# ScalarE copies the first transposed tiles; two weight sums of L1 group 1 are built later

**Trace summary.** How to read it: one execution, slowest core, us unless ns; L and a number is a source line. 1 busy time by engine, 2 the same in 40 slices (tenths; PEclk the granted TensorE clock), 3 DMA queues, 4 the chain that set the end, 5 groups by cost and what they waited for, 6 DMA issues and landing times.

```text
span 2844.9 us, 36737 instructions; the slowest of 8 cores (2828.7 to 2844.9 us)
## 1 busy us (share of the span) xinstructions
PE 2704.7 (95%) x13328; PEld 1229.7 (43%) x13328; DVE 978.4 (34%) x1275; ACT 708.5 (25%) x1155; POOL 167.4 (6%) x287
## 2 busy tenths in 40 slices
PE   3989999998999999997999899999999999999998
PEld 1434444433444444433444444444444444444443
DVE  5656666442111111323676533111114211111142
ACT  1444444301321111102555443111110141111110
POOL 0012222200000000001000000000000000000000
PEclk9999999999999999998999999999999999999999
DMA  5445545466012222576110131222237402222255
GB/s 162 149 122 173 175 137 177 150 207 192 30 52 78 75 78 75 149 190 142 61 46 24 53 133 63 78 75 77 78 88 233 153 23 71 75 78 77 76 162 175
DMA packets 133311, 313.88 MB, mean 110 GB/s; under 512 B 15632, under 2 KB 15632, under 8 KB 132624
## 3 DMA queue, kind: packets, MB, share of 16 engines
q1 hardware_dynamic: 98496, 190.39, 23.0%
q0 software_dynamic: 34208, 119.56, 12.6%
q10 hardware_dynamic: 432, 1.57, 0.2%
HBM read 250.65 MB, written 69.21 MB: 112 GB/s over the span
## 4 chain that ended last, share of the span: by engine, by line
PE 89%; DMA 5%; DVE 2%; issue 2%; ACT 1%; SPq 0%; POOL 0%; DVEq 0%; ACTq 0%; POOLq 0%
PE ps L706 54%; PE ps L663 14%; PE ps L753 11%; PE ps L810 8%; DMA wl<-k2c_scr 4%; ACT xt L1012 1%; PE ps_t L624 0%; DVE d0w L1164 0%; PE ps L804 0%; SPq L408 0%; PE ps_t L779 0%; PE ps L825 0%; DMA pg<-x_scr 0%; DMA xn_scr<-xnf 0%; DVE qb L1149 0%
## 5 line engine op out<-in xcount | busy, mean ns | idle before, releaser
L706 PE MATMUL ps<-act,wl 128*128 128x512 f16 x7168 | 1550.8, 379 | 13.1 <-DVE tmp L1279 12.2
L706 PEld LDWEIGHTS ps<-act,wl 128*128 128x128 fp8e4 x7168 | 701.6, 98 | 861.1 <-issue 18.2
L663 PE MATMUL ps<-xnf,d0w 128*128 128x512 f16 x2048 | 450.4, 382 | 6.3 <-DVE d0w L1164 5.4
L663 PEld LDWEIGHTS ps<-xnf,d0w 128*128 128x128 fp8e4 x2048 | 200.9, 98 | 248.8 <-issue 13.9
L935 ACT ACTIVATE act<-ps,deriv 128x512 f16<-128x512 f32 x256 | 174.3, 688 | 347.8 <-PE ps L663 347.8
L753 PE MATMUL ps<-wl,hid 128*128 128x512 fp8e4 x1024 | 229.5, 384 | 11.2 <-DMA wl<-k2c_scr 11.1
L753 PE MATMUL ps<-wl,act 128*128 128x512 fp8e4 x768 | 182.0, 398 | 24.6 <-DMA wl<-k2c_scr 24.6
L971 ACT ACTIVATE hid<-tmp,deriv 128x512 f16<-128x512 f32 x64 | 46.0, 718 | 560.8 <-DVE tmp L1284 560.8
L1273 DVE TENSOR_TENSOR tmp<-ps,tmp 128x512 f32<-128x512 f32 x64 | 44.3, 691 | 378.6 <-PE ps L706 375.7
L753 PEld LDWEIGHTS ps<-wl,hid 128*128 128x128 f16 x1024 | 100.3, 99 | 137.9 <-issue 22.7
L1279 DVE TENSOR_TENSOR tmp<-ps,tmp 128x512 f32<-128x512 f32 x64 | 44.2, 691 | 316.9 <-PE ps L706 316.9
(11 more groups left out here) (131 smaller groups left out, 1598.2 us busy)
## 6 DMA issues: line engine op xcount, KB each, us to landing
wl<-k1c_scr SPq DMA_DIRECT2D x336, 256.0 KB, 2.6
wl<-k2c_scr SPq DMA_DIRECT2D x224, 256.0 KB, 5.1
k1c_scr<-wl POOLq DMA_DIRECT2D x112, 256.0 KB, 2.4
stg<-k SPq DMA_DIRECT2D x64, 256.0 KB, 6.0
d0w<-d_scr SPq DMA_DIRECT2D x24, 512.0 KB, 3.3
xh<-x_in POOLq DMA_DIRECT2D x18, 512.0 KB, 13.0
u<-k SPq DMA_DIRECT2D x16, 512.0 KB, 6.0
x_scr<-xh POOLq DMA_DIRECT2D x16, 512.0 KB, 4.4
```

Source lines behind the costliest of these rows:

```text
L663: i = e.matmul(bank[b], d0w[:, nb % 3, c, q * 128:(q + 1) * 128], xnf[:, c, th * 512:(th + 1) * 512], start=(c == 0), stop=(c == 7))
L706: m = e.matmul(bank[b], wl1[:, r % 8, c, :], act[:, L1_B[p], c, :], start=(i < 3 and c == 0), stop=(c == 15), skip_group_check=True)
```

**Timings so far.**

| what | value |
|---|---|
| time, median of 3 runs | 2845.72 us (lowest 2844.22) |
| the profiled execution's own time | 2846.45 us |
| its span, slowest core (core 6) | 2844.9 us |
| spans of the eight cores | 2828.7 to 2844.9 us |
| TensorE (PE) busy | 2704.7 us, 95% |
| VectorE (DVE) busy | 978.4 us, 34% |
| ScalarE (ACT) busy | 708.5 us, 25% |
| TensorE's part of the chain that ended last | 89% |

**Computes.**

```python
def ffn(x):                      # k0, k1, k2 are booleans: weights +1 or -1
    h = concatenate([x, -x])     # 2048 features
    h = relu(s0 * (h @ pm1(k0))) * 2      # -> 4096   (L0)
    h = relu(s1 * (h @ pm1(k1))) * 2      # -> 4096   (L1)
    return s2 * (h @ pm1(k2))             # -> 1024   (L2)

x = x + 0.5 * ffn(layernorm(x))           # half passes 0 and 1
x = x + linear_attention(layernorm(x))
x = x + 0.5 * ffn(layernorm(x))           # half passes 2 and 3
```

**Change tried.** ScalarE's program copies tiles 0 to 7 out of PSUM, each after the reciprocal root of the next tile; VectorE's program loses these copies, and the first difference block stands right behind `apply` of the fourth tile. In L1, VectorE builds combinations 2 and 1 of group 1 after group 0's third addition, where it built them after the first; for the later groups the place stays.

```diff
@@ ScalarE, before L0 @@
             e.wait_ge(setup_dve, 12)
-            for c in range(8):
-                rstd_of(0, c)
+            for c in range(9):
+                if c < 8:
+                    rstd_of(0, c)
+                if c:
+
+                    e.wait_ge(tr_done, c)
+                    e.activation(out=xnf[:, :, (c - 1) * 128:c * 128], in_=ps_t[:, :, :],
+                                 func=AF.Copy).then_inc(tr_evac, 1)
@@ VectorE, tr_out (now for tiles 8 to 15 alone) @@
-                n, c = c16 + 8 * f, c16 % 8
+                n, c = c16 + 8 * f, c16 - 8
                 e.wait_ge(tr_done, n + 1)
-                e.tensor_copy(out=(xnf2 if c16 >= 8 else xnf)[:, :, c * 128:(c + 1) * 128],
-                              in_=ps_t[:, :, :]).then_inc(tr_evac, 1)
+                e.tensor_copy(out=xnf2[:, :, c * 128:(c + 1) * 128], in_=ps_t[:, :, :]
+                              ).then_inc(tr_evac, 1)
@@ VectorE, l1 @@
                     e.tensor_tensor(out=tmp[:, U2, :], in0=Y, in1=tmp[:, E1, :], op=ALU.add
                                     ).then_inc(l1d, 1)
-                    if more:
+                    if more and g:
                         build(g + 1, 2)
                         build(g + 1, 1)
                     e.wait_ge(mmp, p1(hp, g, 3))
...
                     e.tensor_tensor(out=tmp[:, CC, :], in0=Z, in1=tmp[:, U3, :], op=ALU.add
                                     ).then_inc(l1d, 1)
+                    if more and g == 0:
+
+                        build(1, 2)
+                        build(1, 1)
                     if more:
                         build(g + 1, 3)
@@ VectorE, before L0 @@
                 stats(0, c)
                 if c:
                     apply(0, c - 1)
-                    tr_out(0, c - 1)
                 if c == 4:
                     make_d0(0)
             apply(0, 7)
-            tr_out(0, 7)
             make_d0(1)
             make_d0(2)
```

**After the run.** Faster: a run takes 0.79% less time than it did.

The changed kernel takes 2823.52 us (median of 7 runs, lowest 2820.83); the kernel before, in 7 runs, 2849.34 us. The ratio is 0.9921, 95% interval [0.9906, 0.9935]: 22.5 us of 2845.7 are gone. Runs in which a die's clock was disturbed are in the medians but not in the ratio. The spans of the eight cores are 2807.2 to 2821.8 us.

The account below looks back on a forecast made before the run. VectorE's in-order waits were taken to hold up TensorE, the limit once the outset is over. About 13 us there plus 7 and perhaps 1 to 2 in L1 made about 21: 2825 us, 8 times in 10 between 2816 and 2836.

Parts of the forecast that it names:

- The first matmuls start 6.4 us earlier (29 instead of 35.4): Outset: with copies on ScalarE, the first difference block starts at about 24.3 us, limited by its input; 6.4 us gained.
- Tiles 4 to 7 take 8.6 us between the matmul halves instead of 12.6: Outset, between the first matmul block's halves: alternating transposes and ScalarE copies need about 8.6 us; 4 us more gained.
- Most of the 3.5 us gap before the ninth tile closes: Outset, 65.76 to 69.23 us: difference blocks 1 and 2 start before the last copies, closing most of the gap.
- Together about 13 us: Whole outset: earlier first matmuls, quicker tiles 4 to 7 and the closed gap; TensorE then limits, so the gain stays.
- L1 keeps 12.2 minus 5 us, and 1 to 2 more from the clock: L1: the 12.21 us wait becomes about 2 and 3 us, gaining 7; full clock perhaps adds 1 to 2.
- The backlog drains within L1: L1's later groups: they need about 15.5 us of VectorE in 24.5, so its lateness works off.
- The end on the other side (delays in several groups, the outset's gain eaten by loads, 2860 us): Strongest slower case: several L1 groups held up over 7 us each, input loads eating the start's gain; 2860 us.
- The sum: Whole kernel: about 21 us off the path of every core, 2845.7 to 2824.7 us.

**Why the prediction was right.**

The main cause of the 22.5 us is that two waits in VectorE's in-order program had held up TensorE. One stood at the outset, where each copy of a transposed tile waited for the transposes: 16.7 us of waiting in eight copies, some 8 of them while TensorE was busy with the first matmul half anyhow. The other stood in L1, where an addition that TensorE needed was queued behind two weight sums whose bytes were still on their way: TensorE idle for 12.21 us. The earlier outset alone brought L1's first matmul from 170.95 to 156.85 us (ratio of the times 0.9941); the later weight sums alone shortened the first L1 from 402.5 to 393.3 us (ratio 0.9966). Each works without the other, and by these points of time they add up: 14.1 and 9.2 us alone, 24.1 us at once.

**The first matmuls start 6.4 us earlier (29 instead of 35.4): nearly.** They started at 30.24 us on the profiled core and at a median of 29.8, which is 5.55 us earlier than before. The prediction had VectorE ready at 22.7 us and held it back to 24.3 for the bytes of the first difference block. VectorE was ready at 22.57 and waited 2.99 us for them, until 25.56; on all eight cores it waited, 1.6 to 4.2 us, until 23.9 to 27.2. So the bound was named rightly and set 1.3 us too low. The 24.3 us was a duration, the longest from issue to landing among ten such loads on one core, and was read as a point of time. The first block's own two loads in the kernel before, issued from 3.4 to 4.0 us, took 18.8 to 22.1 us, so they had landed at about 26 us on that core, an estimate from these rows.

**Tiles 4 to 7 take 8.6 us between the matmul halves instead of 12.6: right, and a little better.** By the medians over the cores they took 8.03 us, on the profiled core 47.71 - 40.07 = 7.64 us. The Trainium skill's page "TensorEngine Tiling (Array Packing)", section "PSUM Bottleneck", advises, for matmuls made faster by tiling the array, using both ScalarE and VectorE to empty PSUM. The measured gain agrees only in part, and this kernel does not tile the array: with all eight copies left on VectorE but moved behind other work, L1's first matmul still came at 159.4 us, against 156.55 with ScalarE's copies and 170.95 before. So four fifths of the outset's gain can be had by taking away what stood behind the waiting copy, without the second engine.

**Most of the 3.5 us gap before the ninth tile closes: right.** Its transposes begin at 57.17 us, in the very end of the second matmul half (47.71 + 9.63 = 57.34). On six of the eight cores no gap is left, on two 0.2 us.

**Together about 13 us: right by the ninth tile, with 1.4 us behind it that were not forecast.** By the medians over the cores the ninth tile's transposes came 13.0 us earlier (69.33 to 56.33). On the two profiled cores it is 12.06: 5.18 (first matmul), 4.95 (tiles 4 to 7) and 3.64 (the gap), less 1.71, because the two halves took 9.83 and 9.63 us where they had taken 9.20 and 8.55. These 1.71 us are a difference between those two cores and no effect of the change: by the medians the two halves together took 18.2 us in either kernel. By L1's first matmul the medians give 14.4 us. What came on top is the clock, which the prediction left out here: in the kernel before, four of the eight cores ran the 64 matmuls behind the ninth tile's transposes in 15.66 us, at a granted clock of 0.57 to 0.60 over the first 4 us, and four in 13.98 us at 1.00; in the changed kernel all eight took 13.98. The low clock is seen best where VectorE had kept the copies, moved behind other work, and a gap of 3.45 us was left. These are the windows of that run (its core 6), with the granted clock third from the end:

```profile
58.00:62.00 4.00, 4.00 (x17) 1.57 (x15) 2.00 (x4) 3.40 (x8) 1.00 (x2) 0.62 0.67 199
62.00:66.00 4.00, 4.00 (x19) 1.74 (x18) 3.79 (x5) 1.49 (x3) 0.00 (x0) 0.96 0.48 194
```

and of the changed kernel (core 7):

```profile
58.00:62.00 4.00, 4.00 (x20) 1.82 (x19) 1.90 (x5) 3.59 (x8) 0.52 (x1) 1.00 0.75 243
62.00:66.00 4.00, 4.00 (x20) 1.80 (x19) 3.90 (x4) 1.40 (x3) 0.00 (x0) 1.00 0.28 116
```

**L1 keeps 12.2 minus 5 us, and 1 to 2 more from the clock: right in the sum; the reason given for the clock's part holds on some cores only.** TensorE waited 1.93 us for its first group 1 weights and 2.64 us for its first addition there: 4.57 in place of 12.21, 7.64 us gained on the profiled cores. By the medians the waits went from 11.5 to 3.8 us, 7.7 gained. Between L1's first and L2's first matmul 9.7 us were gained (9.2 by the median of each core's own stretch), so 1.5 to 2 us are left for the clock. The 96 matmuls behind the 12.21 us wait had taken 23.39 us, and 96 without such a wait took 20.88, on the profiled cores. But the reason that the prediction gave, that matmuls keep the full clock after a shorter wait, held on three cores of the changed kernel: on the other five the granted clock fell to 0.50 to 0.63 behind a wait of 2.17, 2.64 or 3.90 us. On three of those, the 1632 matmuls behind the wait of 2.64 us took 353.9 to 354.1 us where they took 352.4 at the full clock. The granted clock behind the 12.21 us wait was 0.50 of 2.4 GHz, and on the profiled core of the changed kernel 1.00 all through. The Trainium skill, "TensorE: Matmul & The Clock Gate", section "Part 1: The HAM clock gate", names these two levels, 1.2 GHz as the idle one and 2.4 GHz as the busy one; the trace agrees.

**The backlog drains within L1: right.** With the sums alone changed, the second wait (2.64 us) is the last one, and the first L1 takes 393.3 us in place of 402.5.

**The end on the other side (delays in several groups, the outset's gain eaten by loads, 2860 us) did not come.** The loads ate 1.6 to 4.2 us at the first difference block, and VectorE waited for no later block's bytes. From the first half pass's L2 to the end, both kernels take 2263.8 and 2263.6 us by medians. This rest took 2260.85 to 2269.15 us in the five profiled executions, so a loss of a few us there could not be seen; none is seen.

**The sum: 21 us forecast, 22.5 us measured by the ratio, 24.1 us by L2's first matmul.** The outset gave 14.4 us for a forecast of 13, L1 9.7 for 8. The ratios carry several us of the scatter of the rest behind L2's first matmul. The points of time carry less: two kernels with the same outset agree in L1's first matmul to 0.3 us (156.55 and 156.85 us, 170.95 and 170.75 us), so they can tell parts of 1 to 3 us apart where the ratios cannot.

**What to carry to other kernels.**

On an engine that works in order, a wait costs what stands behind it: look at the waits of the engine that is only a third busy, and ask which of its later instructions the bottleneck needs first. Moving the waiting instruction behind work that is ready may bring most of what a second engine would bring. Price a wait of the matmul engine by its length and by the slow matmuls that may stand behind it (on every core behind a wait of over 10 us here, on some cores only behind one of 2 to 4 us), and size small parts by points of time in the trace, as medians over the cores.

**What was not expected of the hardware.**

The length of a short gap does not tell what TensorE's clock does behind it. Three kernels leave a gap before the ninth tile's transposes on all their cores (the kernel before, the one with L1's sums alone changed, and the one with VectorE's copies moved; 24 cores). Behind gaps of 3.27 to 3.38 us the next 64 matmuls took 13.98 us (eight cores), behind gaps of 3.43 to 3.67 us 15.66 us (twelve cores), but also behind gaps of 2.00 to 2.34 us 15.4 to 15.7 us (four cores). With no gap, or one of at most 0.32 us, they took 13.98 us on all sixteen cores of the two kernels with ScalarE's copies. One core of each kind, first from the kernel before (core 0), where 24 matmuls take 5.34 us, then from L1 of the changed kernel (core 0), where 48 take 12.21 us in place of 10.52:

```profile
69.42 0.61 PE L624 MATMUL ps_t<-idn,qb 128*128 128x128 f16 x8 [3.28 <-DVE qb L1149]
...
69.86 5.34 PE L663 MATMUL ps<-xnf,d0w 128*128 128x512 f16 x24
```

```profile
186.23 12.21 PE L706 MATMUL ps<-act,wl 128*128 128x512 f16 x48 [2.17 <-ACT wl L907]
```

What decides between the two is not shown; no run varied it.

The granted clock is best read beside the matmuls' own pace. In the first 4 us of the very first matmul half only 10 to 13 matmuls fit, on all cores of all five kernels, where 20 to 22 fit at full pace later on; yet the rows give a granted clock of 1.00 there. Why is not shown.

ScalarE's copy of a 128x1024 f16 tile from PSUM took 1.02 us, VectorE's 0.69 us, and the slower engine was still the better place by 2.85 us. The first difference block's bytes landed between 23.9 and 27.2 us on the eight cores, although all eight run the same program.
